# Both halves of the product of exponentials and values at the end of a period

### Which function is being tuned?

```python
qh = jnp.einsum('bsd,hdk->hbsk', layernorm(x), W_q)
kh = jnp.einsum('bsd,hdk->hbsk', ctx, W_k)
vh = jnp.einsum('bsd,hdk->hbsk', ctx, W_v)
scores = jnp.einsum('hbsk,hbtk->hbst', qh, kh) / sqrt(8)
attn = jax.nn.softmax(scores, axis=-1)
out = jnp.einsum('hbst,hbtk->hbsk', attn, vh)      # heads are then joined
x = x + tanh(g_xattn) * (out @ W_o.T + b_o)
h = gelu(layernorm(x) @ ternary(W1).T + b1)        # exact gelu
x = x + tanh(g_ffn) * (h @ ternary(W2).T + b2)
```

### What was edited?

In TensorE's period, the first half of `probs_v` no longer stands ahead of `turn_o`; it stands directly ahead of the second half, behind `turn_on` at the end of the period. In the period n = 32 it stands between two chunks of the feed-forward layer's first product. The other engines' programs are unchanged.

```diff
                 project_out(T, n - 3)
                 keyed_scores(T, n - 1, 3)
-                probs_v(T, n - 1, 0)
                 turn_o(T, n - 2)
...
                 if isinstance(T, int) and n == B:
                     up(0, 0, [1])
+                    probs_v(T, n - 1, 0)
                     probs_v(T, n - 1, 1)
                     up(0, 0, [2])
                     turn_on(T, n - 2)
                 else:
                     turn_on(T, n - 2)
+                    probs_v(T, n - 1, 0)
                     probs_v(T, n - 1, 1)
```

### Where does the old version spend its time?

How to read it: one execution, slowest core, us unless ns; L and a number is a source line. 1 busy time by engine, 2 the same in 40 slices (tenths; PEclk the granted TensorE clock), 3 DMA queues, 4 the chain that set the end, 5 groups by cost and what they waited for, 6 DMA issues and landing times.

```text
span 252.2 us, 7866 instructions
## 1 busy us (share of the span) xinstructions
PE 234.9 (93%) x2408; PEld 171.0 (68%) x2408; DVE 174.0 (69%) x536; ACT 159.8 (63%) x423; POOL 128.3 (51%) x307
## 2 busy tenths in 40 slices
PE   4684979979999999999999999998999999999995
PEld 1353657657787778777877787675664666777775
DVE  4886697868999898998999898877745422222113
ACT  2443357868788868887888788877778743333340
POOL 6554476657776787677867776753434210000000
PEclk9998699999999999999999999999999999999999
DMA  4957676676656656566566565650000011100112
GB/s 154 314 146 212 202 199 178 179 217 179 193 156 170 183 161 176 164 165 197 146 176 187 164 176 161 167 157 16 5 3 3 1 44 42 42 13 28 42 44 83
DMA packets 41912, 33.08 MB, mean 131 GB/s; under 512 B 28384, under 2 KB 36448, under 8 KB 41888
## 3 DMA queue, kind: packets, MB, share of 16 engines
q1 hardware_dynamic: 41456, 31.86, 44.8%
q10 hardware_dynamic: 432, 0.92, 1.0%
HBM read 23.99 MB, written 8.39 MB: 128 GB/s over the span
## 4 chain that ended last, share of the span: by engine, by line
PE 53%; POOL 16%; issue 13%; SPq 7%; DVE 5%; DMA 5%; POOLq 1%; ACT 0%; DVEq 0%
PE pO L787 7%; PE pT L771 6%; PE pA L946 6%; PE pS L887 6%; PE pS L758 5%; PE pT L887 5%; PE pO L946 5%; PE pR L802 4%; SPq L304 3%; DMA qa<-nT 3%; POOL parts L388 3%; POOL parts L400 3%; POOL rstd L348 2%; POOL xs L377 2%; PE pB L817 2%
## 5 line engine op out<-in xcount | busy, mean ns | idle before, releaser
L576 DVE TENSOR_REDUCE nmax<-pS 128x4 f32<-128x512 f32 x128 | 87.2, 687 | 18.4 <-PE pS L758 16.6
L425 ACT ACTIVATE probs<-pT 128x512 f32<-128x512 f32 x128 | 77.5, 618 | 2.6 <-PE pT L771 2.1
L348 POOL TENSOR_TENSOR rstd<-ve,mhalf 128x1 f32<-128x1 f32 (+1 forms) x43 | 28.3, 659 | 66.8 <-DVE ve L596 63.2
L758 PE MATMUL pS<-ka,qa 96*128 96x128 bf16 x512 | 50.2, 223 | 3.3 <-DMA ka<-part_dram 2.6
L771 PE MATMUL pT<-qa,ka 128*128 128x128 bf16 x512 | 49.4, 219 | 2.3 <-DMA qa<-nT 2.1
L758 PEld LDWEIGHTS pS<-ka,qa 96*128 96x128 bf16 x512 | 33.4, 99 | 16.4 <-DVE nmax L576 8.2
L771 PEld LDWEIGHTS pT<-qa,ka 128*128 128x128 bf16 x512 | 37.0, 98 | 5.4 <-DMA qa<-nT 2.6
L787 PE MATMUL pO<-probs,va 128*17 128x256 f32 x512 | 40.1, 385 | 0.1
L451 ACT COPY xhT<-pA 128x128 f32<-128x128 f32 x29 | 7.7, 265 | 23.7 <-PE pA L835 22.4
L802 PEld LDWEIGHTS pR<-ident,oT 128*128 128x128 f32 x128 | 13.5, 141 | 13.1 <-issue 13.1
L388 POOL TENSOR_TENSOR parts<-rest,zeros 128x256 bf16<-128x256 f32 x29 | 21.1, 727 | 1.5 <-DVE rest L690 1.5
(11 more groups left out here) (99 smaller groups left out, 444.8 us busy)
## 6 DMA issues: line engine op xcount, KB each, us to landing
qa<-part_dram SPq DMA_DIRECT2D x32, 288.0 KB
ka<-part_dram SPq DMA_DIRECT2D x96, 96.0 KB
part_dram<-parts SPq DMA_DIRECT2D x32, 192.0 KB, 2.9
ctx_sb<-ctxT SPq DMA_DIRECT2D x16, 128.0 KB, 3.4
out<-res SPq DMA_DIRECT2D x7, 256.0 KB, 2.2
xs<-x SPq DMA_DIRECT2D x2, 384.0 KB, 6.3
w_ffn<-W_ffn ACTq DMA_DIRECT2D x1, 514.0 KB, 8.2
qa<-nT SPq DMA_DIRECT2D x32, 12.0 KB
```

What stands on the lines that cost most here:

```text
L348: pool.tensor_tensor(rstd[:, s, which], ve[:, 1 - s, which], mhalf[:, which], ALU.pow).then_inc(rstd_made, 1)
L425: act.activation(probs[:, n % 2, u], pT[u % 2][:, :], ACT.Exp, scale=float(DK) ** -0.5).then_inc(exped, 1)
L576: dve.tensor_reduce(nmax[:, m % 2, u * QUAD:(u + 1) * QUAD], pS[u % 2][:, :].rearrange("p (h s) -> p h s", h=QUAD), AX.X, ALU.max, negate= ...
L758: mm = pe.matmul(pS[u % 2][:, j * P:(j + 1) * P], qa[0:MROW, n % RING, h], ka[0:MROW, n % RING, h], start=True, stop=True)
```

### How fast was the old version?

| | before |
|---|---|
| time, median of 3 runs | 253.81 us (253.31 to 254.59) |
| span of the profiled execution | 252.2 us |
| TensorE matmuls busy | 234.9 us, 93% |
| VectorE busy | 174.0 us, 69% |
| ScalarE busy | 159.8 us, 63% |
| GpSimd busy | 128.3 us, 51% |
| TensorE busy, 100 to 150 us | 50.00 of 50.00 us |
| VectorE busy, 100 to 150 us | 45.22 us |
| ScalarE busy, 100 to 150 us | 40.17 us |
| granted clock of TensorE, 100 to 150 us | 1.00 |

### What happened to the run time?

The kernel now needs 0.8% more time.

| | before | after |
|---|---|---|
| time, median of 19 runs | 253.75 us (252.8 to 255.5) | 255.84 us (254.6 to 259.77) |
| span of the profiled execution | 252.2 us | 253.9 us |
| TensorE busy, 100 to 150 us | 50.00 us | 47.85 us |
| VectorE busy, 100 to 150 us | 45.22 us | 43.84 us |
| ScalarE busy, 100 to 150 us | 40.17 us | 42.61 us |

The ratio of the times is 1.008, with a 95% interval of 1.0059 to 1.0101. (Ratios leave out runs in which the chip was disturbed, so they need not equal the quotient of the medians.) TensorE, which had no idle time between 100 and 150 us before, has some now, and the granted clock is 1.00, the upper of its two levels (2.4 GHz), in that stretch in both.

What follows compares the result with a forecast made beforehand. TensorE, always busy, was taken to set the 5.00 us period. Of 0.18 us saved in entry and drain, a 0.1 us wait for the heads left some 0.08; times 32, 2.6 us: 251.2 us, range 248.5 to 254.8.

Steps and rivals of the forecast that it cites:

- That TensorE's order sets the pace, and a burst pays for its entry and its drain: TensorE, busy throughout, sets the 5.00 us period; joined halves pay entry and drain once, saving 0.18 us a period.
- The entry: Gap ahead of the product's first half, four keyed scores taking 0.31 us against 0.23; put at 0.08 us.
- The drain: Gap behind the product's first half, whose eight instructions must nearly drain before the next stage; put at about 0.1 us.
- That the work between the middle and the period's end moves forward, and that what it needs must be checked: TensorE's work from the middle to the heads' transpose moves forward 0.56 + 0.08 us; that transpose needs VectorE's normalised heads.
- That the heads would be 0.1 us late for their transpose: VectorE's heads come at 3.65 us, handover about 3.70, against a transpose at about 3.59; TensorE waits 0.1 us.
- That ScalarE's copy of the product would be no new loss: ScalarE's copy of the product still follows the same period end, so it adds no new loss.
- That the gain applies to all 32 products alike: The product is formed 32 times, each gaining 0.08 us: 2.6 us in all.
- The way in which it was to end slower: Drain not saved, VectorE's chain stretched by queued row maxima: wait 0.25 us, period about 5.08, time 256.4; slower chance 0.13.

### Why was the prediction wrong?

The main cause, stated outright: with both halves of the product at the period's end, the transpose of the second layernorm's rows, `turn_xh2`, arrives on TensorE before VectorE has read `pB` for x2 (the entry's rows plus the gated attention output), and waits until that is read. It then costs 0.51 us a period, where the joined halves save 0.28 us. In the changed kernel it would have come about 2.0 us behind the period's first scores (114.92 + 0.23 - 113.12), and VectorE's x2 ends 2.29 us behind them; before, it came at 2.72 us (111.86 to 114.58), behind an x2 that ended at 2.26. The steady period, 19 of 32, goes from 5.04 to 5.25 us on average. With the bank alone changed, so that `turn_xh2` need not wait for x2, the kernel took 251.73 us instead of 255.84; with `turn_xh2` alone moved behind the fourth unit of scores it took 250.07 us; the kernel before took 253.75 us beside the change and 254.09 beside these runs.

The prediction said 251.2 us. Point by point:

- **That TensorE's order sets the pace, and a burst pays for its entry and its drain.** Right. The entry was put at 0.08 us and is 0.09 (0.31 us for the four keyed scores ahead of the half before, 0.22 now). The drain was put at 0.1 us and is 0.13 (twice 0.56 us before, 0.99 now). The transposes that followed the half shrank too, in most periods from 0.50 to 0.44 us, which was not foreseen. Together 0.28 us a period, where 0.18 was forecast.
- **That the work between the middle and the period's end moves forward, and that what it needs must be checked.** Here is the step that failed. The prediction moved everything from the middle up to the transpose of the heads forward by 0.64 us, but asked only of the last of these instructions whether its data would be there. `turn_xh2` stands ahead of it and needs its bank free, and the timelines before the change gave the answer: 2.72 - 0.64 = 2.08 us behind the first scores, ahead of x2 at 2.26. The sum put its wait at nothing without a reason.
- **What that wait costs.** The third unit of scores takes 0.63 us to the next start where it took 0.23, and `turn_xh2` itself 0.22 us where it took 0.11: 0.51 us in all. Less the 0.28 us saved it makes +0.23 us, the difference between 5.00 and the 5.24 us of the period looked at, to 0.01 us.
- **That the heads would be 0.1 us late for their transpose.** Right in mechanism, but hidden: behind the wait for x2 everything came later and the heads were in time. With `turn_xh2` moved behind the fourth unit of scores, their transpose starts 0.31 us behind the scores ahead of it instead of 0.22 us, and the product 0.26 us behind that instead of 0.21. That makes 0.14 us, and of the 0.28 us saved 0.14 is left, which is the difference between the plain periods of 5.00 us before and 4.86 us there.
- **That ScalarE's copy of the product would be no new loss.** Right: its copy follows the period's end as before, and no wait for it stands among TensorE's in the steady stretch.
- **That the gain applies to all 32 products alike.** Wrong. Of the 32 periods 19 are steady and lost 3.96 us. The six behind them won 0.94 us: 4.73 us each after the change against 4.89 before. In all but the first of them no new entry is normalised: VectorE has no first layernorm between its row maxima and is through with x2 earlier (in one of them 1.98 us behind the first scores, at 171.66, instead of 2.29), so that wait shrinks; in the last two the transpose of the heads waits 0.30 us each, where it waited 0.49 us before. In the profile the first two periods gave back 1.22 us, mostly one wait of 1.30 us for a DMA that the changed kernel's execution had at 0.36 us. It seems to go with the halves being together: the kernel with the first half put back directly ahead of `turn_xh2` has that wait at 1.25 us again, and the two others with the halves together have it at 0.20 and 0.51 us. Why is not shown, and each has one profile.
- **The way in which it was to end slower.** The prediction saw it in the heads and a lost drain, and priced 256.4 us. The time is near it by luck, for the mechanism is another, and its sum doesn't close either: with the drain not saved, 0.08 us of entry against a wait of 0.25 us makes a period of 5.17 us, not 5.08, and a time of 259 us.

The gain that was looked for exists: with the wait for x2 gone and the halves together, a plain steady period is 4.86 us; with the wait gone and the halves apart (the first half directly ahead of `turn_xh2`, a kernel of 253.51 us) it is 5.00 us.

### What carries over to other kernels?

When a piece of work leaves the middle of an engine's period, everything behind it comes earlier; each of those instructions, not only the last, has to be checked for its data and for the bank that it writes, by its distance from a common start in both timelines. An instruction that never waits in the trace may be less than half a microsecond from doing so, as `turn_xh2` was: it came 0.46 us behind the end of x2, and the 0.14 us between the two after the change show that some of that was needed for the handover. The new short wait was cured here where it arose, by another buffer or by moving the one instruction behind work that was ready, and the saving that it hid came out.

### What did the runs show of the hardware?

- The matmuls of the product, which write to groups of 32 partitions, pay at the change from and to matmuls that write to all 128. Eight take 0.56 us to the next start, sixteen in a row 0.99 us, and the four matmuls ahead of such a burst 0.31 us instead of 0.22. The Trainium skill, page "TensorEngine Tiling (Array Packing)", section "Tiling Modes", says that a change of tiling mode drains TensorE; the trace agrees, with 0.13 us saved where two bursts became one, though no run sets the drain apart from other costs of the change.
- The wait on TensorE cost more than the idle time that the profile gives it. `turn_xh2` showed 0.24 us of idle time, yet starts moved by 0.51 us: 0.40 us ahead of it (0.63 against 0.23) and 0.11 us behind it. Durations of neighbouring matmuls overlap (four scores last 0.39 us, but the next starts after 0.23), and the stop ended that overlap; the ends are modelled, and distances between starts show the whole price.
